# Maxima of a key chunk as one batch of four matmuls, and one pool of five PSUM banks

## The chip, the cores and the metric

The kernel runs on the 8 cores of one Trainium2 chip. Each core computes 256 of the 2048 query tokens (its own two tiles of 128) and recomputes keys and values for all tokens; the cores exchange nothing. The metric is the device time in microseconds of the slowest core. Each core has TensorE (PE, matmuls into the eight PSUM banks), VectorE (DVE), ScalarE (ACT), GpSimd (POOL) and SyncE (SP, which issues the DMAs here). Each engine works through its own instructions in order and waits for the others at semaphores.

## The reference, cut to what matters

```python
x = x_in                                                # 2048 x 256
x = attn(ln(x, g1, b1), ln(x, g1, b1), Wq1, Wk1, Wv1, Wo1, bo1) + x   # layer 1: 2048 keys
x = attn(ln(x, g2, b2), context, Wq2, Wk2, Wv2, Wo2, bo2) + x         # layer 2: 1601 keys, 192 wide
x = (a * gelu(gate)) @ Wf + bf + x                      # a, gate = split(ln(x, g3, b3) @ Wp + bp)

def attn(xq, xc, Wq, Wk, Wv, Wo, bo):                   # 16 heads of 64
    q, k, v = xq @ Wq, xc @ Wk, xc @ Wv
    return softmax(q k^T / 8) v @ Wo + bo
```

## The kernel before, in words

Two heads make a unit; units 0 to 7 are layer 1 (self-attention, 16 key tiles of 128) and units 8 to 15 layer 2 (cross-attention, 13 key tiles, the last of 65 keys). The order of work is written out by hand: `unit_jobs` (L101) puts jobs into the steps (key tiles) of a unit and `schedule` (L145) strings the units together, with jobs of their own before unit 0 and between units 7 and 8. Every engine walks through the same list `STEPS`.

A step of unit u on TensorE is: four matmuls of scores for its key tile (L528, L534: exact part and correction, two heads), then the jobs of the step, then, at every second step, the value products of two earlier tiles (L548, eight matmuls). ScalarE turns the scores into exponentials (L738), GpSimd adds them up (L501). The jobs of a step prepare the next unit T = u + 1: `q` projects its queries, `k` (four chunks of 512 keys in layer 1, 400 or 402 in layer 2) its keys, `v` two tiles of values for the next pair of units, `max` the maxima of the scores over the keys, `row` turns these maxima into a row that a DMA puts under the queries; `sum` and `y` finish unit u - 1.

A key chunk goes through several engines: six (layer 2: five) matmuls into a work bank (L603), two copies by ScalarE that round it to the high part (`hi_ready`, L775), two subtractions by VectorE for the low part, which read the bank once more and free it (L927), and DMAs by SyncE of the high part (L432). VectorE puts the low part off (`late`): in a step it first does the maxima of that step, then the low parts put off in the step before, then the rest.

For the maxima of a chunk TensorE makes four products (two query tiles i, two heads a), each with 64 rows of the array and up to 512 columns, and VectorE reduces each over its keys (L864). In the kernel before one `max` job is a pair of them (one query tile, two heads), so a chunk has two jobs, in two steps one after the other: steps 3 to 10 in units of layer 1, 2 to 9 in units of layer 2. Key jobs are in steps 1, 3, 5, 7 (layer 1) and 0, 2, 3, 5 (layer 2).

The eight PSUM banks are: two for scores, three for maxima used in turn (`max_banks`), one for the attention output, two for all other work (`work_banks`). Outside the units, the two scores banks serve as work banks too. `Counts` (L182) gives each job the bank, of those it may have, that was given out longest ago, and TensorE waits at the start of a job (L573) until the last reader of the bank's earlier content is through. The feed-forward stage at the end uses the maxima banks and the output bank for its hidden products.

## Time and profile before

| | us |
|---|---|
| median of 3 runs | 607.31 (606.54 to 608.09) |
| the profiled execution | 608.31 |
| its span on the slowest core (core 5) | 606.2 |
| spans of the eight cores | 602.2 to 606.2 |
| start to the first scores of unit 0 | 56.1 |
| first maxima of the layers' boundary to the first maxima of unit 8 | 340.4 to 363.0 |

The span is what the profiler saw on one core from its first to its last instruction; the execution's own time is about 2 us longer. PEclk, the granted clock of TensorE, is near full speed in most of the forty slices of the page; it is lower in the slices around 345 us and 580 us. A busy share says how much of the span an engine had an instruction under way. In the timeline a matmul's record lasts longer than the array needs for it, since the next one starts before its end; so distances from start to start are read. "x2" merges instructions of one kind that follow each other.

### The profile page before, as it was taken

How to read it: one execution, taken by the hardware profiler on the slowest of the kernel's cores; microseconds unless marked ns; L12 is line 12 of the kernel's file. 1: busy time of each engine (PE TensorE's matmuls, PEld its weight loads, DVE VectorE, ACT ScalarE, POOL GpSimd, SP SyncE). 2: the span in 40 equal slices, each digit the busy share in tenths (PEclk: the TensorE clock that was granted, in tenths of full speed). 3: DMA queues.
4: the chain of work that ended last, by engine and by line, in shares of the span. 5: the costliest groups of instructions: out<-in, count | busy, mean ns of one | idle time of the engine just before them, and what ended most of it. 6: DMA issues, size and time to landing. Idle time of an engine off the chain costs nothing.

```text
span 606.2 us, 9636 instructions; the slowest of 8 cores (602.2 to 606.2 us)
## 1 busy us (share of the span) xinstructions
PE 560.2 (92%) x3550; PEld 410.9 (68%) x3550; DVE 384.1 (63%) x671; ACT 291.5 (48%) x558; POOL 290.3 (48%) x228
## 2 busy tenths in 40 slices
PE   1689999999999999999999889999999999999468
PEld 1558676777767777676677676667776777666357
DVE  5875836658375673838644437587575847588944
ACT  1525546464554645545463444646464555544231
POOL 5420665545455554556681006575554636477300
PEclk9999999999999999999999869999999999999859
DMA  8421202022021311203100203213030302080000
GB/s 226 127 49 53 72 18 69 21 62 52 10 70 28 69 36 35 64 10 87 44 15 2 68 0 73 54 36 90 11 73 9 73 10 56 23 248 11 1 1 18
DMA packets 21052, 31.40 MB, mean 52 GB/s; under 512 B 3085, under 2 KB 13454, under 8 KB 20750
## 3 DMA queue, kind: packets, MB, share of 16 engines
q1 hardware_dynamic: 21006, 30.79, 19.6%
q8 instruction: 29, 0.48, 0.3%
q14 instruction: 17, 0.14, 0.1%
HBM read 15.53 MB, written 0.26 MB: 26 GB/s over the span
## 4 chain that ended last, share of the span: by engine, by line
PE 84%; DVE 8%; ACT 4%; DMA 2%; issue 2%; SPq 0%; DVEq 0%
PE attn_out L548 18%; PE work L603 13%; PE work L616 12%; PE scores L528 12%; PE max_scores L566 9%; PE scores L534 8%; PE work L653 2%; DMA v_sb<-x 2%; PE scores L616 2%; PE work L627 2%; PE max_scores L712 2%; PE work L645 1%; DVE part_max L864 1%; DVE xn_hi L849 1%; DVE xn_lo L851 1%
## 5 line engine op out<-in xcount | busy, mean ns | idle before, releaser
L501 POOL TENSOR_TENSOR sums<-sums,probs 128x512 f32<-128x512 f32 (+1 forms) x194 | 250.4, 1291 | 138.1 <-ACT probs L738 132.3
L738 ACT ACTIVATE probs<-scores 128x512 f32<-128x512 f32 (+1 forms) x232 | 136.5, 598 | 126.6 <-PE scores L534 121.7
L864 DVE TENSOR_REDUCE part_max<-max_scores 128x1 f32<-128x512 f32 (+2 forms) x256 | 149.2, 627 | 59.6 <-PE max_scores L566 57.6
L528 PE MATMUL scores<-q_hi,k_both 128*128 128x256 f32 (+1 forms) x464 | 134.6, 313 | 0.0
L548 PE MATMUL attn_out<-probs,v_sb 128*64 128x256 f32 (+1 forms) x928 | 126.2, 391 | 0.4 <-ACT probs L738 0.3
L534 PE MATMUL scores<-q_lo,k_one 65*128 65x256 f32 (+1 forms) x464 | 120.7, 283 | 0.7 <-DMA q_lo<-max_rows 0.7
L528 PEld LDWEIGHTS scores<-q_hi,k_both 128*128 128x128 f32 (+1 forms) x464 | 87.2, 188 | 48.1 <-issue 29.5
L775 ACT CAST k_both<-work 64x512 fp32r<-64x512 f32 (+2 forms) x122 | 64.9, 532 | 52.3 <-PE work L603 51.4
L534 PEld LDWEIGHTS scores<-q_lo,k_one 65*128 65x128 f32 (+1 forms) x464 | 87.4, 188 | 2.0 <-issue 0.9
L927 DVE TENSOR_TENSOR k_both<-work,k_both 64x512 fp32r<-64x512 f32 (+2 forms) x122 | 76.6, 628 | 19.0 <-ACT k_both L775 16.6
L548 PEld LDWEIGHTS attn_out<-probs,v_sb 128*64 128x64 f32 (+1 forms) x928 | 56.9, 136 | 42.8 <-issue 15.6
L501 POOL TENSOR_TENSOR sums<-probs 128x512 f32<-128x512 f32 x16 | 21.0, 1312 | 117.8 <-ACT probs L738 117.8
L566 PE MATMUL max_scores<-k_both,q_hi 64*128 64x512 f32 (+2 forms) x256 | 65.7, 481 | 6.1 <-ACT k_both L775 3.3
L787 ACT COPY v_sb<-work 128x512 f32<-128x512 f32 (+1 forms) x51 | 29.1, 573 | 55.9 <-PE work L616 55.8
L927 DVE TENSOR_TENSOR q_lo<-work,q_hi 64x256 fp32r<-64x256 f32 x30 | 12.6, 421 | 58.0 <-ACT q_hi L780 57.8
L566 PEld LDWEIGHTS max_scores<-k_both,q_hi 64*128 64x128 f32 x256 | 26.7, 189 | 27.8 <-ACT k_both L775 5.7
L616 PE MATMUL work<-w_v_parts,xn_hi 128*128 128x256 f32 x232 | 42.7, 286 | 0.0
L603 PE MATMUL work<-xn_hi,w_k 128*128 128x512 f32 x116 | 38.6, 414 | 0.0
L932 DVE RECIPROCAL sum_recip<-work 128x256 f32<-128x256 f32 x14 | 24.6, 1758 | 19.0 <-PE work L645 19.0
L616 PEld LDWEIGHTS work<-w_v_parts,xn_hi 128*128 128x128 f32 x232 | 33.6, 189 | 2.2 <-issue 2.2
L603 PE MATMUL work<-ctx_hi,w_k 128*128 128x400 f32 (+1 forms) x64 | 25.6, 400 | 0.0
L603 PEld LDWEIGHTS work<-xn_hi,w_k 128*128 128x128 f32 x116 | 19.7, 189 | 7.9 <-issue 5.3
(136 smaller groups left out, 654.7 us busy)
## 6 DMA issues: line engine op xcount, KB each, us to landing
k_one<-k_both SPq DMA_DIRECT2D x64, 128.0 KB, 2.3
k_one<-k_both SPq DMA_DIRECT2D x48, 100.0 KB, 2.2
w_qk<-wqk SPq DMA_DIRECT2D x16, 256.0 KB, 3.6
v_sb<-x SPq DMA_DIRECT2D x4, 512.0 KB, 9.5
w_v<-wv SPq DMA_DIRECT2D x8, 256.0 KB, 3.9
w_o<-wo SPq DMA_DIRECT2D x16, 128.0 KB, 2.1
v_sb<-wp SPq DMA_DIRECT2D x1, 2048.0 KB, 10.2
k_one<-k_both SPq DMA_DIRECT2D x16, 100.5 KB, 2.3
```

The source lines that it names most:

```text
L501: nc.gpsimd.tensor_tensor(acc, probs[0:rows, (g - 1) % RING, :] if t == 1 else acc, probs[0:rows, g % RING, :], ALU.add).then_inc(sums_add ...
L528: nc.tensor.matmul(dst, k_both[b][a][:, cut], q_hi[b][a][:, :], start=True, stop=False)
L534: last = nc.tensor.matmul(dst, k_one[b][a][:, cut], q_lo[b][:, a, :], start=False, stop=True)
L548: last = nc.tensor.matmul(out_bank[a * HALF:(a + 1) * HALF, 0:QUERIES], v_sb[0:m, Q % 2, t, col:col + HALF], probs[0:m, g % RING, a * QUER ...
L566: nc.tensor.matmul(max_banks[n % 3][:, 0:width], q_hi[T % 2][a][rows, i * P:(i + 1) * P], k_both[T % 2][a][rows, start:start + width], sta ...
L603: last = nc.tensor.matmul(work[:, 0:width], w_k[0:rows, part, :], src[0:rows, start:start + width], start=(n == 0), stop=(n == len(terms) ...
L616: last = nc.tensor.matmul(work[0:m, (t % 2) * QUARTER:(t % 2 + 1) * QUARTER], src[0:rows, t * P:t * P + m], w_v_parts[Q % 2][0:rows, part, :],
L738: nc.scalar.activation(probs[0:m, g % RING, :], score_banks[g % 2][0:m, :], ACT.Exp, scale=SCALE).then_inc(probs_ready, 1)
L775: last = nc.scalar.copy(k_both[T % 2][a][rows, start:start + width], work[rows, 0:width])
L787: nc.scalar.copy(v_sb[0:m, Q % 2, 2 * n:2 * n + tiles, :], work[0:m, 0:tiles * QUARTER].rearrange("p (t n) -> p t n", n=QUARTER)).then_inc ...
L864: nc.vector.tensor_reduce(part_max[:, a * Q_TILES + i, j:j + 1], max_banks[n % 3][:, 0:width], AX.X, ALU.max).then_inc(max_taken, 1)
L927: last = nc.vector.tensor_tensor(lo, work_of(job)[rows, 0:width], hi.bitcast(FP32), ALU.subtract)
```

## The change: a batch of four, and one pool of banks

One `max` job is now a whole chunk: four matmuls one after the other (both heads of query tile 0, both heads of query tile 1). In units of layer 1 the jobs are in steps 3, 5, 7 and 9, in units of layer 2 in steps 2, 4, 6 and 8; the odd steps of layer 2 and the even ones of layer 1 have none any more. The three maxima banks and the two work banks become one pool of five. Each of a batch's four matmuls and each other job takes a bank from this pool, the one given out longest ago; outside the units other jobs may also have the two scores banks, as before. VectorE's low part of a key chunk outside the units isn't put off any more but done at the key job's own place. Before the feed-forward stage TensorE waits for the readers of all seven banks.

```diff
@@ unit_jobs
-        for n, t in enumerate(range(3, 11) if layer == 0 else range(2, 10)):
-            slots[t].append(max_job(T, n))
+        for j, t in enumerate((3, 5, 7, 9) if layer == 0 else (2, 4, 6, 8)):
+            slots[t].append(("max", T, j))
@@ schedule, before unit 0
-             ("token_norm", 3), ("k", 0, 0), *parts("split", 2), *parts("turn", 3), max_job(0, 0), max_job(0, 1),
-             *parts("split", 3), ("k", 0, 1), max_job(0, 2), ("v", 0, 0), max_job(0, 3), ("k", 0, 2), max_job(0, 4),
-             ("v", 0, 1), max_job(0, 5), ("k", 0, 3), ("v", 0, 2), max_job(0, 6), ("v", 0, 3), max_job(0, 7),
+             ("token_norm", 3), ("k", 0, 0), *parts("split", 2), *parts("turn", 3), ("max", 0, 0),
+             *parts("split", 3), ("k", 0, 1), ("v", 0, 0), ("max", 0, 1), ("k", 0, 2), ("v", 0, 1),
+             ("max", 0, 2), ("k", 0, 3), ("v", 0, 2), ("v", 0, 3), ("max", 0, 3),
@@ schedule, between units 7 and 8
-            for n in range(2 * K_CHUNKS):
-                jobs += [max_job(u, n)] + (fill[10 + n // 3:11 + n // 3] if n % 3 == 2 else [])
-            jobs += [("row", u), *fill[12:]]
+            for j in range(K_CHUNKS):
+                jobs += [("max", u, j)] + (fill[10 + j:11 + j] if j < 3 else [])
+            jobs += [("row", u), *fill[13:]]
@@ new
+def max_parts(job):
+
+    return [("max", job[1], job[2], i, a) for i in range(Q_TILES) for a in range(2)]
@@ Counts
+            banks = range(POOL_BANKS + 2) if step.tile is None else range(POOL_BANKS)
+                    for part in max_parts(job):
+                        place += 1
+                        self.take(part, range(POOL_BANKS), place)
...
+    def take(self, job, banks, place):
+
+        bank = self.bank[job] = min(banks, key=lambda b: self.latest[b])
+        self.used[bank] += 1
+        self.latest[bank] = place
+        self.uses[job] = self.used[bank]
@@ banks
-        max_banks = [psum(f"max_scores{n}") for n in range(3)]
-        work_banks = [psum(f"work{n}") for n in range(2)] + score_banks
-        ff_banks = max_banks + [out_bank]
+        work_banks = [psum(f"work{n}") for n in range(POOL_BANKS)] + score_banks
+        ff_banks = work_banks[:3] + [out_bank]
@@ TensorE
-            def max_pair(job):
+            def max_scores(job):
+                _, T, j = job
...
+                pe.wait_ge(hi_ready, COUNTS.split["k", T, j] + 1)
+                for part in max_parts(job):
+                    i, a = part[3:]
+                    if uses[part] > 1:
+                        pe.wait_ge(taken(part), uses[part] - 1)
                     rows = slice(a * HALF, (a + 1) * HALF)
-                    nc.tensor.matmul(max_banks[n % 3][:, 0:width], q_hi[T % 2][a][rows, i * P:(i + 1) * P],
+                    nc.tensor.matmul(work_of(part)[:, 0:width], q_hi[T % 2][a][rows, i * P:(i + 1) * P],
                                      k_both[T % 2][a][rows, start:start + width],
                                      start=True, stop=True).then_inc(max_ready, 1)
...
-            for bank in range(2, 4):
-                used = max((uses[job] for job in uses if bank_of[job] == bank), default=0)
-                pe.wait_ge(work_taken[bank], used)
+            for bank in range(POOL_BANKS + 2):
+                pe.wait_ge(work_taken[bank], COUNTS.used[bank])
@@ VectorE
+                    for n, part in enumerate(max_parts(job)):
+                        i, a = part[3:]
+                        dve.wait_ge(max_ready, 4 * COUNTS.max_number[job] + n + 1)
+                        nc.vector.tensor_reduce(part_max[:, a * Q_TILES + i, j:j + 1], work_of(part)[:, 0:width], AX.X,
+                                                ALU.max).then_inc(taken(part), 1)
...
-                    if job[0] == "k":
+                    if job[0] == "k" and step.tile is not None:
                         late.append(job)
```

## Rows read from the trace of the kernel before

**Rows 1.** The page, busy us, share of the span and instructions of each engine.
```profile
PE 560.2 (92%) x3550; PEld 410.9 (68%) x3550; DVE 384.1 (63%) x671; ACT 291.5 (48%) x558; POOL 290.3 (48%) x228
```

**Rows 2.** Timeline, unit of layer 1: start us, us, what, idle before.
```profile
141.39 0.49 PE L566 MATMUL max_scores<-k_both,q_hi 64*128 64x512 f32 x2
...
143.51 1.17 ACT L775 CAST k_both<-work 64x512 fp32r<-64x512 f32 x2 [1.41 <-PE work L603]
...
143.67 0.28 PE L534 MATMUL scores<-q_lo,k_one 65*128 65x256 f32 x1
...
143.88 0.49 PE L566 MATMUL max_scores<-k_both,q_hi 64*128 64x512 f32 x2
...
144.31 1.08 PE L548 MATMUL attn_out<-probs,v_sb 128*64 128x256 f32 x8
144.41 1.29 DVE L864 TENSOR_REDUCE part_max<-max_scores 128x1 f32<-128x512 f32 x2 [0.57 <-PE max_scores L566]
...
145.73 1.39 DVE L927 TENSOR_TENSOR k_both<-work,k_both 64x512 fp32r<-64x512 f32 x2
...
146.00 0.49 PE L566 MATMUL max_scores<-k_both,q_hi 64*128 64x512 f32 x2
```

**Rows 3.** Timeline, scores and values with no maxima between.
```profile
273.78 0.28 PE L534 MATMUL scores<-q_lo,k_one 65*128 65x256 f32 x1
...
273.99 1.08 PE L548 MATMUL attn_out<-probs,v_sb 128*64 128x256 f32 x8
```

**Rows 4.** Timeline, first maxima at the boundary of the layers.
```profile
340.43 0.62 PE L566 MATMUL max_scores<-k_both,q_hi 64*128 64x400 f32 x3 [0.42 <-ACT q_hi L780]
...
341.93 1.66 PE L566 MATMUL max_scores<-k_both,q_hi 64*128 64x400 f32 x3 [0.87 <-DVE part_max L864]
```

**Rows 5.** Timeline, unit 9 of layer 2.
```profile
387.12 1.16 DVE L927 TENSOR_TENSOR k_both<-work,k_both 64x400 fp32r<-64x400 f32 x2 [0.16 <-ACT k_both L775]
...
387.19 0.45 PE L566 MATMUL max_scores<-k_both,q_hi 64*128 64x400 f32 x2
...
387.56 0.45 PE L603 MATMUL work<-ctx_hi,w_k 128*128 128x400 f32 x1
...
388.31 1.05 DVE L864 TENSOR_REDUCE part_max<-max_scores 128x1 f32<-128x400 f32 x2
...
390.15 0.29 PE L534 MATMUL scores<-q_lo,k_one 65*128 65x256 f32 x1
...
391.76 0.28 PE L528 MATMUL scores<-q_hi,k_both 128*128 128x256 f32 x1
```

**Rows 6.** Timeline, unit 7, a key job with no maxima ahead.
```profile
302.06 0.29 PE L534 MATMUL scores<-q_lo,k_one 65*128 65x256 f32 x1
...
303.09 0.28 PE L528 MATMUL scores<-q_hi,k_both 128*128 128x256 f32 x1
```

**Rows 7.** Timeline, unit 10, whose start has a weight split.
```profile
412.60 0.45 PE L603 MATMUL work<-ctx_hi,w_k 128*128 128x400 f32 x1
...
413.22 1.16 DVE L927 TENSOR_TENSOR k_both<-work,k_both 64x400 fp32r<-64x400 f32 x2
```

**Rows 8.** Timeline, the row job and first scores of the start.
```profile
53.09 0.27 PE L631 MATMUL scores<-ident,query_max 128*4 128x128 f32 x1
...
56.19 0.28 PE L534 MATMUL scores<-q_lo,k_one 65*128 65x256 f32 x1
```

**Rows 9.** Timeline, the row job of the boundary and unit 8's first maxima.
```profile
354.44 0.37 PE L631 MATMUL scores<-ident,query_max 128*4 128x128 f32 x1 [1.05 <-DVE query_max L868]
...
363.04 0.45 PE L566 MATMUL max_scores<-k_both,q_hi 64*128 64x400 f32 x2 [0.79 <-ACT k_both L775]
```

**Rows 10.** Windows: us, busy by engine, PEclk, DMA share, GB/s.
```profile
341.00:342.00 1.00, 0.13 (x2) 0.08 (x1) 0.97 (x3) 0.00 (x0) 0.00 (x0) 1.00 0.85 236
343.00:360.00 17.00, 15.29 (x54) 12.03 (x55) 6.45 (x14) 3.86 (x7) 0.00 (x0) 0.50 0.07 19
```

**Rows 11.** Timeline, feed-forward, the first wait for ctx_lo.
```profile
584.46 0.79 PE L712 MATMUL max_scores<-ctx_lo,xn_hi 128*128 128x256 f32 x2 [0.40 <-DVE ctx_lo L904]
```

More of the change, by code:

```diff
@@ L40 @@
 K_CHUNKS = 4
+POOL_BANKS = 5
 DIRECT_TILES = 3
@@ L186, in __init__ @@
         self.number, self.bank, self.uses, self.split, self.max_number = {}, {}, {}, {}, {}
-        self.turned, self.value_last = {}, {}
-        used = [0] * 4
-        between = True
+        self.value_last = {}
+        self.used = [0] * (POOL_BANKS + 2)
+        self.latest = list(range(-POOL_BANKS - 2, 0))
+        place = 0
         for step in steps:
-            between = step.tile is None
+            banks = range(POOL_BANKS + 2) if step.tile is None else range(POOL_BANKS)
             for job in step.jobs:
                 if job[0] == "max":
-                    self.max_number[job] = 2 * len(self.max_number)
+                    self.max_number[job] = len(self.max_number)
+                    for part in max_parts(job):
+                        place += 1
+                        self.take(part, range(POOL_BANKS), place)
                 if job[0] in WORK:
-                    n = self.number[job] = len(self.number)
-                    banks = range(4) if between else range(2)
-                    self.bank[job] = min(banks, key=lambda b: (self.last(b, n), b))
-                    used[self.bank[job]] += 1
-                    self.uses[job] = used[self.bank[job]]
+                    self.number[job] = len(self.number)
+                    place += 1
+                    self.take(job, banks, place)
                 if job[0] in SPLIT:
@@ L205, in __init__ @@
                     self.value_last[job[1]] = job
-    def last(self, bank, n):
-        return max((m for job, m in self.number.items() if m < n and self.bank.get(job) == bank), default=-1)
+    def take(self, job, banks, place):
[3 more added lines that the diff above has]
+        self.uses[job] = self.used[bank]
     def uses_before(self, bank, tile, steps):
@@ L371, in xattn_block @@
         max_ready = sem("max_ready")
-        max_taken = sem("max_taken")
         query_max_ready = sem("query_max_ready")
         work_ready = sem("work_ready")
-        work_taken = [sem(f"work_taken{n}") for n in range(4)]
+        work_taken = [sem(f"work_taken{n}") for n in range(POOL_BANKS + 2)]
         hi_ready = sem("hi_ready")
@@ L574, in work_job @@
                     pe.wait_ge(taken(job), uses[job] - 1)
-                if bank_of[job] >= 2 and unit_tiles > 0:
+                if bank_of[job] >= POOL_BANKS and unit_tiles > 0:
                     pe.wait_ge(probs_ready, unit_tiles)
@@ L855, in job_part @@
                 if kind == "max":
[L856 removed]
+                    _, T, j = job
                     width = LAYERS[layer_of(T)].max_chunks[j][1]
[L858 removed]
+                    if j == 0 and T > 0:
                         dve.wait_ge(query_max_ready, T)
[L861 to L867 removed]
+                    for n, part in enumerate(max_parts(job)):
[3 more added lines that the diff above has]
+                                                ALU.max).then_inc(taken(part), 1)
+                    if j == K_CHUNKS - 1:
+                        dve.wait_ge(taken(part), uses[part])
                         nc.vector.tensor_reduce(query_max[:, :], part_max[:, :, :], AX.X,
```

30 lines of the change are left out of this document (7 added, 23 removed).

## The prediction, made before the changed kernel ran

> **What bounds the kernel now.** I read the busy shares first: TensorE is busy for 92% of the span, VectorE for 63%, ScalarE and GpSimd for 48% each [rows 1]. So the time is TensorE's, plus the few places where it waits. Then I read the timeline of one attention unit of layer 1, to see what one pair of maxima costs TensorE. The two matmuls of a pair use different halves of the array and start together; a pair at 143.88 starts 0.21 us after the last scores matmul, and the values behind it start 0.42 us later [rows 2]. Without a pair, values start 0.21 us after the last scores matmul [rows 3]. A pair ahead of values therefore costs 0.63 - 0.21 = 0.42 us. Its own stream is shorter: at the layer boundary the third of three maxima in a row lengthens the group to 0.62 us [rows 4] from the 0.45 us of a pair [rows 5], so it starts 0.17 us after the first (400 columns), which scales to 0.21 us for 512. The rest of a pair's cost is the change into and out of the half-array form. Last I read the units of layer 2, for what VectorE does between two matmuls that will now share a bank.
>
> **The change, part by part.** The program's units are numbered 0 to 15 as in the code; M0 to M3 are the batches of maxima, k0 to k3 the key jobs, v a value job.
>
> *Layer 1, units 0 to 6.* Each chunk loses the pair in the even step, which stands ahead of values: -0.42. Its two matmuls join the pair of the odd step: +0.21. Seven units of four chunks: 28 x 0.21 = 5.9 us saved. Does a bank wait eat it? The pool is taken in a fixed turn of five, so each job gets the bank of the job five places before it. In layer 1 key jobs and batches of four alternate, so k2 gets k1's bank, and it comes free when VectorE has written the low part of k1. From a batch's start at 0: the key job starts at 0.21 + 0.42 = 0.63 and ends about 1.3 later; ScalarE's copy for it starts 2.12 after the pair in the old order (143.51 against 141.39), now 0.21 later at 2.33, and takes 1.17; the low part takes 1.39, so the bank is free at 4.9 to 5.0. The old period of a chunk is 146.00 - 141.39 = 4.61 us; the new one 4.40, and the next key job would start at 5.03 [rows 2]. The two are equal within 0.1 us. VectorE's own four reductions of 0.645 (2.6 us) fit ahead of that low part. I take 0; with a late wake-up of 0.1 at three jobs in seven units it would be +2.
>
> *Layer 2, units 8 to 14: what is saved.* Here a batch stands at an even step and the pair that goes stood at an odd one, ahead of a key job, a value job or scores. With a pair, last scores matmul to next scores takes 391.76 - 390.15 = 1.61 us [rows 5]; the same key job without one takes 303.09 - 302.06 = 1.03 [rows 6]. Saved 0.57 (I take it for the value jobs and the bare steps as well), less 0.17 for the joined pair: 0.40 x 28 = 11.2 us. Both ends: 0.21 if the exit were as cheap as in layer 1, 0.40 as read; 5.9 to 11.2.
>
> *Layer 2: what waits.* The order of takes in a unit is q, k0, M0 (four), k1, k2, M1 (four), k3, M2 (four), then a value job in units 10 to 13 and M3. Five places back:
> k1 gets k0's bank. M0 starts at 387.19; a key job behind it could start at 387.19 + 0.17 + 0.37 = 387.73, but k0's low part runs from 387.12 to 388.28 [rows 5]. With 0.05 to wake: 0.6 us, in seven units 4.2 us. In units 10 and 12 a weight split stands ahead of it on VectorE: k0's low part ends at 413.22 + 1.16 = 414.38, the key job could start at 412.60 + 0.17 [rows 7]: 1.1 us more each, 2.2 us.
> k3 gets k2's bank. k2's low part is held back on VectorE until M1's reductions are through (maxima go first in a step). From M1's start: the first reduction begins about 0.5 later (144.41 behind 143.88 [rows 2]), four take 2.1 (1.05 for two [rows 5]), the low part 1.16, so the bank is free at 3.8 with the wake-up. TensorE has by then: second pair 0.17, exit 0.37, values and the next scores 1.70 - 0.21 + 0.12 = 1.6 (144.31 to 146.00 [rows 2], less the entry into a pair); it stands at k3 at 2.15. Wait 1.7 us, in seven units 11.9 us. Everything on TensorE is behind it in order, so nothing covers it.
> The job behind M2 gets k3's bank. In units 10 to 13 that is a value job, in the same position: 1.7 us each, 6.8. In units 8, 9 and 14 it is M3, one scores block (0.57) later: 1.1 each, 3.3.
> Together 4.2 + 2.2 + 11.9 + 6.8 + 3.3 = 28.4 us of new waits. Bounds: if the waits are read 0.3 us too long at each of the 21, 22; they cannot be far longer, because every term is a row: 31.
>
> *Where neither trace nor sum is sharp.* At the start, three banks made the fourth of the first eight maxima wait, each later batch waited for ScalarE's copies, and key jobs' low parts stood behind maxima on VectorE. With five banks the low part goes at once, the first key job comes 1.3 us earlier, and two idle stretches of TensorE shrink. Laid out job by job with the durations above, the row job comes at about 48.8 instead of 53.09, and the first scores, 3.1 us behind it by the row's DMA [rows 8], at 51.9: -4.3 us. Bounds -1.5 (the first wait alone) and -5.5.
> At the boundary of the layers VectorE's sixteen reductions ran with gaps, because three banks were full: TensorE waits 0.87 us for one at 341.93 [rows 4]. With five they run back to back from 341.30, 16 x 0.53 = 8.5 us, and the row job comes at about 350.3 instead of 354.44; it has one value job behind it as cover instead of two. The first batch of unit 8 would then start at about 357.1 instead of 363.04 [rows 9], -5.9. But TensorE stands idle meanwhile, and the granted clock was 0.50 (the 1.2 GHz level) from 343 to 360, after a microsecond in which TensorE was busy for 0.13 us [rows 10]. After this change such a stretch comes at about 348 to 353 and so the low level reaches into unit 8. I take half: -3. Bounds 0 and -5.9.
> The feed-forward stage now waits for the last reader of all seven banks. Its third product waits for VectorE anyway [rows 11]; the first four matmuls begin about 0.9 us later and end about 0.2 after that point: +0.2, bounds 0 and 0.9. It is paid once.
> Semaphores on the max parts, the order of the DMAs and GpSimd's adds stay as they are: 0.
>
> *The sum.* -5.9 - 11.2 + 28.4 - 4.3 - 3.0 + 0.2 = +4.2 us. The profiled execution took 608.31 us with a span of 606.2; the median of three runs is 607.31, 1.0 lower. So 611.5 at a full clock.
>
> *A rule weighed.* VectorE is busy for 384 us of 606, so in total it has room [rows 1]. The Trainium skill (TensorEngine Tiling (Array Packing), PSUM Bottleneck) says that packing the array speeds up TensorE and not the emptying of PSUM, which can then set the pace. By a total the rule would change nothing, since VectorE's work is the same before and after; the banks' turn is what makes it bite here, in bursts.
>
> **The clock.** A wait of 1.7 us leaves TensorE about as thin, for its surroundings, as it was at 341, where the clock fell; the waits are 13 of that length (seven at k3, four at value jobs, two at k1). Whether it falls in layer 2 no row shows. At the low level TensorE is slower, but then VectorE is early and the wait shrinks. A stretch at the low level costs 1 to 2 us net, by a pair's stream of 0.17 that becomes 0.33 and the waits it swallows. I take one or two such stretches in the forecast, +2: **613.5 us**.
>
> **The rivals.**
> *Faster.* The same waits, but the savings at their upper ends: 0.40 per chunk in layer 1 too (+5.3 more saved), 5.5 at the start, 5.9 at the boundary, no low clock. Then 607.3 + 28.4 - 22.4 - 5.5 - 5.9 = 602 us. The place that decides is k3's wait: with savings in full the change pays as soon as a unit of layer 2 waits for less than about 4.8 us in all. For it: entry and exit costs are very steady in the trace. Against it: in layer 1 the values pay the entry cost themselves [rows 3].
> *No change*, where boundary and start give all and the forecast's other terms hold: 607 to 609.
> *The clock falls at most long waits.* Thirteen stretches at about 1 to 1.5 us, and the boundary gives 0: 611.5 + 3 + 13 to 16 = about 628; with half of them 621. For it: the row at 341. Against it: the scores and values around a wait are dense.
> *The batch doesn't stream.* If the second pair had to leave and enter anew, nothing is saved in the units: 611.5 + 17.1 = 629. Against it: the three in a row at 340.43 [rows 4].
>
> **How the numbers follow.** Forecast 0.52 (609.5 to 617), clock falls 0.17, no streaming 0.03, no change 0.10, faster 0.18. 0.3% is 1.8 us, about what a measurement of this kernel tells from no change. Slower by more than that: 0.52 + 0.17 + 0.03 = 0.72. The range for 8 in 10: from 602.5, which takes in most of the faster case, to 622, which leaves out the far end of the clock's case. The likeliest case alone: 609.5 to 617.
>
> **What would show it.** In the profile after: in units 0 to 6 a unit shorter by 0.8 us; in units 8 to 14 TensorE idle ahead of the key matmuls and value matmuls, released by VectorE's low part, 0.6, 1.7 and 1.7 (or 1.1) us per unit, and each of these units longer by 1.6 to 3.6 us; first scores near 52; the row job of the boundary about 4 us closer to the first batch there. The forecast is wrong if TensorE doesn't wait at k3, if layer 1's units don't get shorter, or if the granted clock is 0.5 within layer 2.

## The result: slower by 1.2%, and where each part of it stands

The changed kernel took 614.82 us (median of 5 runs; 613.74 is the fastest) against 607.83 us for the kernel before in the same session (606.54 to 608.44). The ratio is 1.0117, 95% interval 1.0098 to 1.0136. (A program on eight cores has a slower state, whatever the kernel; its runs, such as one of 668.67 us here, are left out of every ratio.)

The page of the changed kernel, from its span (slowest core 7) to the chain of waits by engine; after it the same two lines of the chain for the kernel before:

```profile
span 613.6 us, 9636 instructions; the slowest of 8 cores (608.0 to 613.6 us)
PE 543.5 (89%) x3550; PEld 404.8 (66%) x3550; DVE 379.9 (62%) x671; ACT 290.8 (47%) x558; POOL 291.1 (47%) x228
PEclk9999999999999999997899799979999999989859
PE 71%; DVE 18%; ACT 5%; issue 3%; DMA 2%; SPq 0%; DVEq 0%; ACTq 0%
```
```profile
PE 84%; DVE 8%; ACT 4%; DMA 2%; issue 2%; SPq 0%; DVEq 0%
```

TensorE is busy for 16.7 us less than in [rows 1] and yet the span is 7.4 us longer: the work became shorter and the waits grew by more. The chain says for whom: VectorE's share went from 8% to 18%. Three dips in PEclk are new, in the 19th and 20th slices (about 285 us), in the 27th (from 399 us) and in the 36th (from 537 us).

The span by stage, each measured from one unit's first scores to the next one's, on the slowest core of either trace (core 5 before, core 7 after). The predicted column is the prediction's own terms, sorted by stage; together they are, up to rounding, the +4.2 of its sum:

| stage | before | after | measured | predicted |
|---|---|---|---|---|
| start to the first scores | 56.1 | 48.6 | -7.5 | -4.3 |
| units 0 to 5 | 212.9 | 208.2 | -4.7 | -5.0 |
| unit 6 | 31.0 | 33.4 | +2.4 | -0.8 |
| unit 7 and the boundary | 57.9 | 52.6 | -5.3 | -3.0 |
| unit 8 | 24.1 | 27.7 | +3.6 | +1.8 |
| unit 9 | 26.0 | 27.9 | +1.9 | +1.8 |
| unit 10 | 29.4 | 35.5 | +6.1 | +3.5 |
| unit 11 | 28.3 | 30.4 | +2.1 | +2.4 |
| unit 12 | 29.4 | 32.7 | +3.3 | +3.5 |
| unit 13 | 28.3 | 30.4 | +2.1 | +2.4 |
| unit 14 | 25.0 | 28.3 | +3.3 | +1.8 |
| unit 15 and the end | 58 | 58 | +0.1 | +0.2 |
| low clock, wherever it falls | | | (in the rows above) | +2 |

These add up to +7.4 measured and +6.2 predicted. The start differs between the cores of one execution by 2.6 us after and 4.7 us before; the median of the eight went from 53.9 to 48.7, -5.2.

In the lines of the changed kernel L571 is a batch of maxima, L608 a key job and L621 a value job of TensorE; L868 are VectorE's reductions of the maxima and L931 its low parts; L779 is ScalarE's copy of the keys.

**Layer 1.** The timeline of unit 5, changed kernel (start us, us, what, idle before):

```profile
267.24 1.39 DVE L931 TENSOR_TENSOR k_both<-work,k_both 64x512 fp32r<-64x512 f32 x2 [0.44 <-ACT k_both L779]
268.09 0.72 PE L571 MATMUL work<-k_both,q_hi 64*128 64x512 f32 x4
...
268.74 0.72 PE L608 MATMUL work<-xn_hi,w_k 128*128 128x512 f32 x2
...
272.50 0.73 PE L571 MATMUL work<-k_both,q_hi 64*128 64x512 f32 x4
```

A chunk's period is 272.50 - 268.09 = 4.41 us, where [rows 2] had 4.61 and 4.40 was predicted. The batch streams as four. The key job starts 0.65 after it; the low part whose bank it takes ends at 268.63, so bank and TensorE are ready within 0.1 us of each other, as the prediction had it. Only in unit 0 does a key job wait, k1 for the low part of k0 (0.51 us in this line), and unit 0 gained 0.2 us and not 0.84:

```profile
55.79 0.72 PE L608 MATMUL work<-xn_hi,w_k 128*128 128x512 f32 x2 [0.51 <-DVE k_both L931]
```

**Layer 2.** Unit 9, the unit of [rows 5]:

```profile
375.62 1.16 DVE L931 TENSOR_TENSOR k_both<-work,k_both 64x400 fp32r<-64x400 f32 x2 [0.15 <-ACT k_both L779]
375.69 0.64 PE L571 MATMUL work<-k_both,q_hi 64*128 64x400 f32 x4
376.83 0.45 PE L608 MATMUL work<-ctx_hi,w_k 128*128 128x400 f32 x1 [0.51 <-DVE k_both L931]
...
380.65 0.99 ACT L779 CAST k_both<-work 64x400 fp32r<-64x400 f32 x2 [0.32 <-PE work L608]
...
381.02 0.64 PE L571 MATMUL work<-k_both,q_hi 64*128 64x400 f32 x4
381.51 2.02 DVE L868 TENSOR_REDUCE part_max<-work 128x1 f32<-128x400 f32 x4 [1.29 <-PE work L571]
...
383.56 1.16 DVE L931 TENSOR_TENSOR k_both<-work,k_both 64x400 fp32r<-64x400 f32 x2
...
384.77 0.45 PE L608 MATMUL work<-ctx_hi,w_k 128*128 128x402 f32 x1 [1.41 <-DVE k_both L931]
...
390.20 0.64 PE L571 MATMUL work<-k_both,q_hi 64*128 64x402 f32 x4 [1.04 <-DVE k_both L931]
```

Read the second wait from its end: the key job k3 starts at 384.77, when the low part of k2 is through (383.56 + 1.16 = 384.72); that one stood behind M1's four reductions (381.51 to 383.53) although ScalarE had its input ready at 380.65 + 0.99 = 381.64. The three waits are 0.5, 1.4 and 1.0 us as the records have it (idle from the modelled end of the matmul before), and 0.6, 1.6 and 1.1 from the start that would have been natural. The source view of the key projections over layer 2 sums up their share:

```profile
its engine sat idle before it (us, times) until:
  DVE k_both L931: 15.4, 14
```

Value jobs wait another 5.7 us in 4 and the last batches 3.0 us in 3 for the same writer: 24.1 us over 21 waits, where the prediction counted 28.4 from start to start. The number of waits is the predicted one.

**The boundary**, whose rows before are [rows 4, 9]:

```profile
332.78 0.63 PE L571 MATMUL work<-k_both,q_hi 64*128 64x400 f32 x3 [0.40 <-ACT q_hi L784]
...
335.89 5.88 DVE L868 TENSOR_REDUCE part_max<-work 128x1 f32<-128x400 f32 x12 [0.23 <-PE work L571]
...
342.12 0.27 PE L636 MATMUL scores<-ident,query_max 128*4 128x128 f32 x1 [2.23 <-DVE query_max L872]
```

Twelve of the sixteen reductions run back to back, and the row job comes 9.3 us behind the first maxima instead of 14.0. The wait for it grew from 1.05 to 2.23 us, as the prediction said of the missing cover.

**The clock.** Windows of core 7 (us, busy us by engine, granted clock, DMA share, GB/s):

```profile
284.00:296.00 12.00, 10.72 (x41) 7.29 (x41) 2.86 (x5) 2.52 (x5) 4.41 (x4) 0.57 0.10 33
346.00:348.00 2.00, 2.00 (x7) 1.72 (x7) 0.00 (x0) 0.87 (x4) 0.00 (x0) 0.50 0.00 0
370.50:398.30 27.80, 23.57 (x155) 16.36 (x153) 18.27 (x31) 13.12 (x27) 17.40 (x14) 1.00 0.18 44
406.00:408.00 2.00, 2.00 (x9) 1.10 (x10) 0.90 (x3) 0.97 (x2) 0.19 (x1) 0.50 0.43 161
540.00:545.00 5.00, 4.34 (x19) 3.47 (x21) 1.47 (x4) 1.58 (x3) 1.87 (x2) 0.66 0.88 346
```

Ahead of unit 15 the granted clock falls to 0.50, the 1.2 GHz level, in four places on this core: at unit 6's longest wait (284.8 us, and it stays down into unit 7, to 295), at the boundary (343 to 350 us; the kernel before had it too, for 17 us, [rows 10]), at the wait of unit 10 that ends at 404.8 us, and at a wait of 1.42 us in unit 14 (from 540.8 us). Unit 9 has three waits and keeps the full clock. On core 7 such stretches cost 2.2 us in unit 6 (33.4 against 31.2 on core 1, the only one that kept its clock there), 2.1 us in unit 7 (52.6 against 50.5 on cores where the stretch of unit 6 ended with it), 2.8 in unit 10 (35.5 against 32.65 on core 6, the only one that kept its clock there) and 1.4 in unit 14. On the other cores, where the stretch is shorter, one costs its unit mostly 1.3 to 1.6 us.

**Unit 6** has a wait that the prediction did not have. Changed kernel, then the kernel before:

```profile
276.80 9.50 POOL L506 TENSOR_TENSOR sums<-sums,probs 128x512 f32<-128x512 f32 x7 [1.78 <-ACT probs L742]
...
280.09 0.85 DVE L853 CAST w_k<-w_qk 128x256 fp32r<-128x256 f32 x1
...
280.98 1.44 DVE L855 TENSOR_TENSOR w_k<-w_qk,w_k 128x256 fp32r<-128x256 f32 x1
...
282.34 1.74 DVE L936 RECIPROCAL sum_recip<-work 128x256 f32<-128x256 f32 x1
...
284.12 1.06 DVE L939 TENSOR_TENSOR o_norm<-o_raw,sum_recip 128x256 f32<-128x256 f32 x1
285.28 2.04 PE L658 MATMUL work<-w_o,o_norm 128*128 128x256 f32 x4 [2.06 <-issue]
```
```profile
293.26 0.28 DVE L849 CAST w_k<-w_qk 128x256 fp32r<-128x256 f32 x1
...
293.58 0.42 DVE L851 TENSOR_TENSOR w_k<-w_qk,w_k 128x256 fp32r<-128x256 f32 x1
...
294.37 5.39 POOL L501 TENSOR_TENSOR sums<-sums,probs 128x512 f32<-128x512 f32 x4 [1.40 <-ACT probs L738]
294.81 1.76 DVE L932 RECIPROCAL sum_recip<-work 128x256 f32<-128x256 f32 x1 [0.80 <-PE work L645]
...
296.60 0.68 DVE L935 TENSOR_TENSOR o_norm<-o_raw,sum_recip 128x256 f32<-128x256 f32 x1
297.38 1.10 PE L653 MATMUL work<-w_o,o_norm 128*128 128x256 f32 x4 [0.60 <-issue]
```

The same split of key weights takes 0.85 + 1.44 us where seven of GpSimd's adds run beside it without a gap, and 0.28 + 0.42 where GpSimd pauses. It stands ahead of the reciprocal and of o_norm, which are late by that much, and TensorE waits 2.06 us for o_norm instead of 0.60 ("issue" here stands for the wait, since the profile shows no releaser). The low clock begins in that wait. Core 1 has the same wait of 2.06 us and no low clock; its unit 6 takes 31.2 us, 0.1 more than before.

### The profile page after: what moved, and what is told of

It reads as the page before. It is cut to its first block, busy times and chain, and to the rows that moved or that the text cites. A ratio compares the mean times of both kernels' runs of the same rounds, so it can differ in the third digit from the quotient of the medians.

```text
span 613.6 us, 9636 instructions; the slowest of 8 cores (608.0 to 613.6 us)
## 1 busy us (share of the span) xinstructions
PE 543.5 (89%) x3550; PEld 404.8 (66%) x3550; DVE 379.9 (62%) x671; ACT 290.8 (47%) x558; POOL 291.1 (47%) x228
## 4 chain that ended last, share of the span: by engine, by line
PE 71%; DVE 18%; ACT 5%; issue 3%; DMA 2%; SPq 0%; DVEq 0%; ACTq 0%
PE attn_out L554 14%; PE work L608 11%; PE work L621 11%; PE scores L534 10%; PE scores L540 7%; DVE part_max L868 6%; PE work L571 5%; DVE k_both L931 5%; ACT q_hi L784 3%; PE work L658 2%; PE work L632 2%; DMA v_sb<-x 2%; PE work L716 2%; PE scores L621 2%; PE work L650 1%
## 5 line engine op out<-in xcount | busy, mean ns | idle before, releaser
L868 DVE TENSOR_REDUCE part_max<-work 128x1 f32<-128x512 f32 (+2 forms) x256 | 143.9, 625 | 40.3 <-PE work L571 38.9
L534 PE MATMUL scores<-q_hi,k_both 128*128 128x256 f32 (+1 forms) x464 | 136.1, 316 | 0.0
L554 PE MATMUL attn_out<-probs,v_sb 128*64 128x256 f32 (+1 forms) x928 | 128.9, 397 | 0.4 <-ACT probs L742 0.3
L540 PE MATMUL scores<-q_lo,k_one 65*128 65x256 f32 (+1 forms) x464 | 122.8, 287 | 1.9 <-DMA q_lo<-max_rows 1.9
L534 PEld LDWEIGHTS scores<-q_hi,k_both 128*128 128x128 f32 (+1 forms) x464 | 88.9, 192 | 48.4 <-issue 35.7
L779 ACT CAST k_both<-work 64x512 fp32r<-64x512 f32 (+2 forms) x124 | 66.0, 533 | 73.7 <-PE work L608 72.8
L931 DVE TENSOR_TENSOR k_both<-work,k_both 64x512 fp32r<-64x512 f32 (+2 forms) x124 | 78.0, 629 | 35.3 <-ACT k_both L779 33.8
L540 PEld LDWEIGHTS scores<-q_lo,k_one 65*128 65x128 f32 (+1 forms) x464 | 89.3, 192 | 3.6 <-issue 2.3
L931 DVE TENSOR_TENSOR q_lo<-work,q_hi 64x256 fp32r<-64x256 f32 x32 | 13.5, 421 | 63.3 <-ACT q_hi L784 63.1
L571 PE MATMUL work<-k_both,q_hi 64*128 64x512 f32 (+2 forms) x256 | 45.1, 422 | 3.7 <-DVE k_both L931 3.0
L608 PE MATMUL work<-xn_hi,w_k 128*128 128x512 f32 x120 | 40.5, 419 | 0.9 <-DVE k_both L931 0.5
L621 PE MATMUL work<-w_v_parts,xn_hi 128*128 128x256 f32 x224 | 40.8, 285 | 0.0
L608 PE MATMUL work<-ctx_hi,w_k 128*128 128x400 f32 (+1 forms) x64 | 26.9, 420 | 15.4 <-DVE k_both L931 15.4
L621 PEld LDWEIGHTS work<-w_v_parts,xn_hi 128*128 128x128 f32 x224 | 32.5, 189 | 2.3 <-DVE k_both L931 2.2
L571 PEld LDWEIGHTS work<-k_both,q_hi 64*128 64x128 f32 x256 | 20.2, 186 | 13.8 <-issue 3.9
L608 PEld LDWEIGHTS work<-xn_hi,w_k 128*128 128x128 f32 x120 | 20.5, 191 | 11.9 <-DVE k_both L931 8.8
```

Of the source, the lines that this page charges most:

```text
L534: nc.tensor.matmul(dst, k_both[b][a][:, cut], q_hi[b][a][:, :], start=True, stop=False)
L540: last = nc.tensor.matmul(dst, k_one[b][a][:, cut], q_lo[b][:, a, :], start=False, stop=True)
L554: last = nc.tensor.matmul(out_bank[a * HALF:(a + 1) * HALF, 0:QUERIES], v_sb[0:m, Q % 2, t, col:col + HALF], probs[0:m, g % RING, a * QUER ...
L571: nc.tensor.matmul(work_of(part)[:, 0:width], q_hi[T % 2][a][rows, i * P:(i + 1) * P], k_both[T % 2][a][rows, start:start + width], start= ...
L608: last = nc.tensor.matmul(work[:, 0:width], w_k[0:rows, part, :], src[0:rows, start:start + width], start=(n == 0), stop=(n == len(terms) ...
L621: last = nc.tensor.matmul(work[0:m, (t % 2) * QUARTER:(t % 2 + 1) * QUARTER], src[0:rows, t * P:t * P + m], w_v_parts[Q % 2][0:rows, part, :],
```

## The experiments

Times are medians; each ratio is against the kernel before on the same chip (607.6 to 608.6 us), with its 95% interval. "Units" are medians over the cores without low clock, unless said otherwise.

| kernel | us | ratio | interval |
|---|---|---|---|
| changed kernel | 614.82 | 1.0117 | 1.0098 to 1.0136 |
| e1 low parts first | 594.54 | 0.9772 | 0.9736 to 0.9808 |
| e2 key jobs elsewhere | 595.4 | 0.9791 | 0.9741 to 0.9840 |
| e3 pairs in the pool | 621.19 | 1.0217 | 1.0176 to 1.0259 |
| e4 batches, but pairs in layer 2 | 601.26 | 0.9888 | 0.9849 to 0.9928 |
| e5 batches with 3 banks | 663.87 | 1.0920 | 1.0894 to 1.0945 |
| e6 three moves on e1 | 603.8 | 0.9926 | 0.9904 to 0.9947 |
| e7 weight splits to step 1 | 610.84 | 1.0048 | 1.0032 to 1.0064 |
| e8 kernel before, low parts first | 631.0 | 1.0376 | 1.0352 to 1.0401 |
| e9 e1 and splits in step 12 | 586.14 | 0.9640 | 0.9605 to 0.9674 |
| e10 e2 and splits in step 12 | 587.76 | 0.9659 | 0.9630 to 0.9688 |
| e11 kernel before, splits moved | 608.28 | 1.0009 | 0.9991 to 1.0028 |
| e12 short adds in unit 6 | 611.1 | 1.0040 | 1.0019 to 1.0062 |

**Is it the order on VectorE that TensorE waits for? (e1, e2)** The first leaves TensorE's program and the banks alone and only turns two loops of VectorE:

```diff
@@ VectorE, in a step
-                for job in maxima:
-                    job_part(job)
                 if maxima or step.tile is not None:
                     for job in late:
                         job_part(job)
                     late = []
+                for job in maxima:
+                    job_part(job)
```

> The changed kernel, but in a step that has both, VectorE does the low parts put off from the step before ahead of the maxima. Only steps 4 and 6 of layer 2's units have both. My theory (k3 and the job behind M2 wait for a bank whose low part stands behind four reductions): both waits go, about 1.6 us at k3 in seven units, 1.6 at the value job in four, 1.1 at M3 in three, 21 us, and 2 to 4 us of low clock in layer 2 with them: 614.8 - 23 = 590 to 594 us, units 9, 11 and 13 about 25.2, 27.2 and 27.2 us long. Rival (VectorE is simply too slow for a burst of four reductions; its work is the same here): units of layer 2 within 0.5 us of the changed kernel's 27.9 and 30.4, 612 to 615 us.

Measured: 594.54 us, half a microsecond above the expected range. Unit 9 is 25.6, units 11 and 13 are 27.1, unit 14 is 24.7; 10 and 12 are 29.35, and 30.9 with a low stretch, which four cores still have in unit 10 and all eight in unit 12, where k1's wait of 1.6 us is left. The second experiment leaves VectorE's order and gives each low part a step without maxima:

```diff
-        for j, t in enumerate((1, 3, 5, 7) if layer == 0 else (0, 2, 3, 5)):
+        for j, t in enumerate((1, 3, 5, 7) if layer == 0 else (0, 2, 4, 6)):
```

> The changed kernel, but in layer 2's units the key jobs stand in steps 0, 2, 4 and 6, each behind a batch, so that batches and key jobs alternate as in layer 1 and each key job's bank was last that of the key job before it. VectorE's order is the changed kernel's. My theory: the waits at k3 and behind M2 go as with the swapped order, the wait at k1 stays, and each of the two moved key jobs pays 0.2 us for standing behind a batch: 591 to 596 us. Rival (VectorE too slow for the burst): 612 to 615 us.

Measured: 595.4 us; units 9, 11 and 14 are 25.5, 27.4 and 24.5. Two edits that share nothing but the place of the low part on VectorE take away 20.3 and 19.4 us. The rival, a VectorE too slow for the burst, expected 612 to 615 us from both and is ruled out. The waits at k3 and behind M2 are shown to be that place, and both kernels are faster than the kernel before.

**What is the pool worth alone, and the batch alone? (e3, e4, e5)** e3 has the pool of five with pairs as before:

```diff
-            for j, t in enumerate((3, 5, 7, 9) if layer == 0 else (2, 4, 6, 8)):
-                slots[t].append(("max", T, j))
+            for n, t in enumerate(range(3, 11) if layer == 0 else range(2, 10)):
+                slots[t].append(("max", T, n // 2, n % 2))
```

> The pool of five banks alone: maxima in pairs, in the steps and places of the kernel before. My theory: the start and the boundary of the layers keep most of their gain (3 to 5 us each), units of layer 1 are as long as before (36.1, 36.2), and units of layer 2 get about 0.7 us longer, since k3 has k2's bank here too but only two reductions ahead of the low part: 602 to 608 us. Rival (the gains at start and boundary come from the batches, not from the banks): 607 to 613 us.

Measured: 621.19 us, a miss. Units of layer 1 became 1.8 to 2.1 us longer, which was expected nowhere, and the start kept 53.2 us (median of the cores). The timeline of a layer-1 unit shows why:

```profile
224.34 0.68 DVE L872 TENSOR_REDUCE part_max<-work 128x1 f32<-128x512 f32 x1
225.06 1.39 DVE L935 TENSOR_TENSOR k_both<-work,k_both 64x512 fp32r<-64x512 f32 x2
...
226.50 0.50 PE L625 MATMUL work<-w_v_parts,xn_hi 128*128 128x256 f32 x2 [0.68 <-DVE k_both L935]
```

With pairs, the low part of a key job is put off into the next step, whose own pair is reduced first (to 225.02); the job five places on, here a value job, needs the bank 0.7 us before it is free. The kernel before is spared that, since its pairs have banks of their own. Key jobs wait in the same way. So the pool by itself is a loss.

e4 has the batches at the start, in layer 1 and at the boundary, and the pairs in layer 2's units only:

> The changed kernel, with pairs in steps 2 to 9 as before in layer 2's units, batches everywhere else. My theory: start, layer 1 and boundary as in the changed kernel (about -5, -3, -4 us against before), layer 2 as in the kernel with pairs in the pool (+0.7 us a unit): 598 to 603 us. Rival (what is lost in layer 2 is due to the pool, not to the batches): 612 us and more.

Measured: 601.26 us, with layer 1 as in the changed kernel, and layer 2's units 26.5, 30.35, 29.5, 30.34, 29.5 and 25.6 for 9 to 14: still 0.5 to 1.2 us over the kernel before. Its trace shows 3.7 us of waits for low parts there, at one pair of maxima in each unit (2.6) and at value jobs (1.1), which is e3's reason; that it makes up the whole excess is not shown. The total is in the expected range, and outside layer 2's units (start, layer 1, boundary) the medians of the cores add up to about 15 us less than before, where the prediction gave 13.2.

e5 is the kernel before with batches of four, but with three banks for maxima and two for the rest:

> The kernel before with the batches of the change but its own banks: three for maxima in turn, two for work. The fourth matmul of each batch needs the first one's bank. My theory (a batch is only worth its saving with four banks free for it): from the first matmul 0.53 until VectorE starts, 0.65 (0.53 in layer 2) for the reduction, 0.1 to wake, less the 0.2 at which it would have come: about 1.0 us more per batch, 56 in the units, less the 17 us saved by batching there: 640 to 655 us. Rival (the third and fourth matmul would have been hidden behind each other's entry cost anyway, the pool is of no use): 600 to 610 us.

Measured: 663.87 us; the direction was right, the size 9 us short. The waits by line say it plainly (us in total, times, longest):

```profile
PE max_scores L566 <- DVE part_max L865: 42.9, 64, 2.2
```

There are 64 batches and 64 such waits: the fourth matmul of every batch waits for the first bank. A batch of four is worth something only where four banks are free at once, which is what the pool is for.

**Is "low parts first" simply a better order? (e8)** The same two loops turned in the kernel before:

> The kernel before with VectorE's low parts ahead of the maxima and nothing else. My theory (in the kernel before no bank waits for a low part that stands behind maxima, so the order is worth nothing): 606 to 609 us, units 9, 11 and 13 as before within 0.3 us. Rival (the order is a gain by itself, and the first experiment's 20 us are not the banks'): 590 to 603 us.

Measured: 631.0 us, slower by 3.8%, a miss. Layer 1's units became 2.7 us longer.

```profile
PE max_scores L566 <- DVE part_max L864: 10.3, 25, 0.9
```

In the kernel before these waits are 2.2 us in 5. With three banks for maxima it is the reductions that free the scarce bank, and the low part ahead of them, which itself waits 1.2 to 1.6 us for ScalarE's copy in this trace, makes them late. Three times in a unit of layer 1 the second matmul of a pair starts 0.89 us after the first instead of with it. Which of the two goes first depends on whose bank is needed first. That is what the change turned round, and it left VectorE's order as it was.

**Unit 6 and the weight splits (e6, e7, e9 to e12).** e6 put three moves on top of e1: k1 ahead of M0 in step 2 of layer 2, the splits of value weights (units 10, 12) in step 1, and unit 6's split of key weights in step 13.

> The changed kernel with four shifts: VectorE's low parts ahead of maxima (as in the first experiment); in step 2 of layer 2's units the key job ahead of the batch, so it no longer waits for k0's low part; the split of the value weights of layer 2 in step 1, behind k0's low part; unit 6's split of key weights in step 13 instead of 10. My theory: against the first experiment's 594.5, 0.6 us less in seven units, 1.1 less in units 10 and 12, 1 to 2 less in unit 6, and without waits over 1 us no low clock in layer 2 outside the start of unit 8, 3 less: 583 to 587 us, units 9, 11 and 13 about 25.0, 26.5 and 26.5. Rival (the low clock in units 10 and 12 comes with the value work, not with waits): it stays there and the time is 586 to 590.

Measured: 603.8 us, 9 us worse than e1: a miss by 17. Unit 9 was 26.5 instead of 25.6, unit 10 33.4 to 34.7.

```profile
374.62 1.16 DVE L931 TENSOR_TENSOR k_both<-work,k_both 64x400 fp32r<-64x400 f32 x2
375.83 0.45 PE L608 MATMUL work<-ctx_hi,w_k 128*128 128x400 f32 x1 [1.32 <-DVE k_both L931]
```

I had moved one job and not counted the others' places again: with k1 ahead of M0, k2 is five places behind k1 and not behind a maximum, and k1's low part stands behind M0's reductions. In units 10 and 12 the split in step 1 (1.38 + 1.65 us beside GpSimd's adds) stands ahead of all that, and k2 waits up to 4.1 us. Unit 6 did go to 29.8 us. e7 has the two moves of splits alone:

> The changed kernel with only the two weight splits moved: unit 6's split of key weights from step 10 to 13, layer 2's split of value weights from step 0 to 1. My theory: unit 6, 32.6 us on most cores, waits at its y job because that split runs ahead of the reciprocal on VectorE; it goes to 30 to 30.5, and its low clock goes. In units 10 and 12 k1 waits 1.0 us less and the clock falls less often: 34.2 to 31.6 to 33.2. Together 606 to 611 us. Rival for unit 6 (TensorE has no work to fill its last steps, whatever VectorE does): it stays at 31 or more.

Measured: 610.84 us, within the range, but only unit 6 went as expected: it is 29.77 us and its low clock is gone. Without low clock units 10 and 12 take 33.25 us, 0.6 more than the changed kernel's 32.65, where a fall was expected; their medians fell from 34.2 only because fewer cores have the low clock there. In step 1 the split stands between k0's low part and the reductions of M0 and takes 1.39 + 1.65 us beside GpSimd's adds instead of 0.43 + 0.69: k1 waits 0.5 us instead of 1.6, but k2 now waits 0.8 us for a reduction. e9 and e10 move it a whole unit's end ahead instead, on top of e1 and of e2:

```diff
-    wv = {2: 2, 4: 3, 6: 4, 7: 5, 10: 6, 12: 7}.get(u)
+    wv = {2: 2, 4: 3, 6: 4, 7: 5, 9: 6, 11: 7}.get(u)
...
-        slots[0] += [("wv", wv), ("load_wv", wv + 1)]
+        slots[0 if layer == 0 else 12] += [("wv", wv), ("load_wv", wv + 1)]
...
-        slots[10].append(("wk", u + 2))
+        slots[13 if u == 6 else 10].append(("wk", u + 2))
```

> The changed kernel with VectorE's late low parts ahead of the reductions of their step, unit 6's split of its key weights in step 13 rather than 10, and layer 2's splits of value weights (units 10 and 12) moved from step 0 of their unit to step 12 of the unit ahead. Theory (VectorE's place in the step is what TensorE waits for, and the weight splits are a load of the same kind that must not stand ahead of the first reductions of a unit): unit 6 takes 29.8 us, units 9, 11, 13 and 14 take 25.6, 27.1, 27.1 and 24.7, and units 10 and 12 fall from 29.35 (30.9 with low clock) to 28.1 to 28.4; the time is 585 to 588 us. Rival (the splits only wait elsewhere, as they did when they were moved to step 1): units 10 and 12 stay at 29.3 or above, and the time is 590 to 593 us.

> The changed kernel with the key jobs of layer 2 in steps 0, 2, 4 and 6, VectorE's order as in the changed kernel, and the same two moves of the splits (unit 6's key weights to step 13, layer 2's value weights to step 12 of the unit ahead). Theory: units 9, 11 and 14 take 25.5, 27.4 and 24.5 us, units 10 and 12 about 28.5 against 29.7, unit 6 29.8; the time is 585 to 589 us. Rival (the splits only wait elsewhere): units 10 and 12 stay at 29.6 or above, and the time is 591 to 594 us.

Measured: **586.14 us** and 587.76 us, 3.6% and 3.4% faster than the kernel before. In e9 units 10 and 12 are 28.3, and the same within 0.1 us on all eight cores; no unit between 0 and 14 but the boundary has low clock. Unit 9 of e9, and its waits by line:

```profile
373.72 1.16 DVE L931 TENSOR_TENSOR k_both<-work,k_both 64x400 fp32r<-64x400 f32 x2 [1.45 <-ACT k_both L779]
374.91 2.02 DVE L868 TENSOR_REDUCE part_max<-work 128x1 f32<-128x400 f32 x4
375.25 0.35 PE L608 MATMUL work<-ctx_hi,w_k 128*128 128x402 f32 x1
...
379.53 1.09 PE L571 MATMUL work<-k_both,q_hi 64*128 64x402 f32 x4
```
```profile
PE work L608 <- DVE k_both L931: 4.1, 8, 0.5
```

The low part ends at 374.88, and k3 starts at 375.25 without a wait; the 15.9 us of key jobs waiting for that line fell to 4.1, one of 0.5 in each unit at k1. What is left beside it is 0.4 us within M3 (1.09 us for four matmuls instead of 0.64). e11 asks whether the splits' new places help by themselves:

> The kernel before with nothing of the change, only the two moves of weight splits: unit 6's key weights in step 13 rather than 10, and layer 2's value weights (units 10 and 12) in step 12 of the unit ahead. It tells how much of the gain of the best version belongs to the moves and how much to batches in a pool of five. Theory (the splits hurt where a bank's low part stands behind them, and the pairs with their own banks hardly wait for it): units 10 and 12 fall from 29.35 to about 28.4, as long as units 11 and 13, and unit 6 from 31.0 to 30.5; the time is 604 to 606 us, so that 18 us of the best version's gain are the change's with its waits removed. Rival (the gain of the moves is the same here): 599 to 601 us.

Measured: 608.28 us, ratio 1.0009: no difference, and units 10 and 12 stay at 29.35, unit 6 at 31.03. Both expectations were wrong for the units. The kernel before did not wait behind the splits at all, so none of the 22 us between it and e9 is there without batches in a pool of five; in units 10 and 12 the moves pay only where a shared bank stands behind the split.

e12 tests the cause of unit 6's length, with the order left alone. GpSimd adds up only 16 of 512 columns for eight key tiles of unit 6, so the sums of exponentials are incomplete and its output is not the kernel's:

```diff
-                nc.gpsimd.tensor_tensor(acc, probs[0:rows, (g - 1) % RING, :] if t == 1 else acc,
-                                        probs[0:rows, g % RING, :], ALU.add).then_inc(sums_added, 1)
+                wide = slice(0, 16 if u == 6 and 5 <= t <= 12 else BANK)
+                nc.gpsimd.tensor_tensor(acc[:, wide], probs[0:rows, (g - 1) % RING, wide] if t == 1 else acc[:, wide],
+                                        probs[0:rows, g % RING, wide], ALU.add).then_inc(sums_added, 1)
```

> The changed kernel, where GpSimd's adds of key tiles 5 to 12 of unit 6 are made on 16 columns instead of 512 (those sums of exponentials are incomplete); all semaphores, VectorE's and TensorE's instructions and their order stay. It asks what makes unit 6 long. Theory (VectorE's split of key weights is slow because GpSimd's adds run beside it, and it stands ahead of the reciprocal, whose product TensorE waits for): the split takes 0.28 and 0.42 us again instead of 0.85 and 1.44, TensorE waits about 0.5 us for the product instead of 2.06, the low clock at 285 us goes, and unit 6 takes 29.8 to 30.4 us; the time falls by 1 to 3 us, to 612 to 614. Rival (the split's length has another cause, or the unit's length has): the split stays at 2.3 us in all, unit 6 at 31.2 to 33.4, and the time at 614 to 616.

Measured: 611.1 us, and unit 6 is 29.4 us on all eight cores, both a little below the theory's 612 to 614 and 29.8 to 30.4.

```profile
281.56 0.22 POOL L507 TENSOR_TENSOR sums<-sums,probs 128x16 f32<-128x16 f32 x1 [1.12 <-ACT probs L743]
...
282.55 0.29 DVE L854 CAST w_k<-w_qk 128x256 fp32r<-128x256 f32 x1
...
282.87 0.43 DVE L856 TENSOR_TENSOR w_k<-w_qk,w_k 128x256 fp32r<-128x256 f32 x1
...
285.49 0.42 DVE L940 TENSOR_TENSOR o_norm<-o_raw,sum_recip 128x256 f32<-128x256 f32 x1
```
```profile
284.00:296.00 12.00, 11.65 (x82) 8.57 (x80) 5.44 (x7) 6.27 (x12) 7.31 (x6) 1.00 0.19 51
```

Without the long adds beside them the same VectorE instructions take 0.29, 0.43 and 0.42 us instead of 0.85, 1.44 and 1.06, and the granted clock over 284 to 296 us is 1.00 instead of 0.57. TensorE's wait for the product is 0.35 us instead of 2.06. The cause of unit 6 is shown: neither e7 nor e12 has its wait or its low clock.

## Why the prediction came out as it did

The direction, the mechanism and most of the sum held: +6.2 us over the span was forecast and +7.4 measured. But the small difference is partly luck, since terms that missed have both signs.

- **The waits of layer 2** held. They stand where they were placed (k1, k3, the job behind M2), in the predicted number and length, and units 9, 11, 12 and 13 are within 0.3 us of their terms. e1 and e2 show the cause by removing them.
- **The savings of layer 2** (0.40 a chunk) held with them: in e9, where only the waits at k1 and within M3 are left, 25.95 - 1.6 + 0.6 + 0.4 = 25.4 stands against a unit 9 of 25.6.
- **Layer 1** held as a mechanism: the period is 4.41 us, and units 1 to 5 gained 0.7 to 1.2 us. The step that took nothing for bank waits in all 28 chunks failed at unit 0, where k1 does wait (0.51 us).
- **Unit 6 is the step that failed outright**: -0.84 us forecast, +2.4 measured; +0.1 on core 1, whose clock stayed up, so about 1 us of the miss is the wait and 2.2 the low clock at it. The prediction put GpSimd's adds at 0 because they "stay as they are", and so moved the work of layer 1 against TensorE's and VectorE's own order and never against GpSimd's. The new phase laid a split of weights beside an unbroken run of adds, it took 2.3 us instead of 0.7, and o_norm's product was late. e7 (split elsewhere) and e12 (adds cut short) both take that away.
- **The clock** was taken as one or two stretches in layer 2, +2 us. The term was mis-sized: it fell at unit 6 as well, and on core 7 costs 6.3 us in units 7, 10 and 14, three times the term, besides 2.2 in unit 6; on a median core units 6, 10 and 12 lose about 1.5 us each, 4.6 together. From unit 9 to 14 a core has one to four stretches, so it was right that the clock does not fall at most of the thirteen waits. But the prediction also names a granted clock of 0.5 within layer 2 as a sign that the forecast is wrong. That sign came, and it contradicts the prediction's own +2, which assumes such stretches.
- **The start** (-4.3) came to -5.2 on the median core and -7.5 between the two slowest ones, and **the boundary with unit 8** (-3.0 + 1.8 = -1.2) to -1.7 on core 7, but -3.8 on cores whose clock was up through most of unit 7. Half of the boundary's gain was taken off for the clock; the low stretch there turned out short (about 7 us on core 7, ended by 350, against 17 us before, [rows 10]), so nearer to the full -5.9 would have been right. On core 7 these two came out 3.7 us below their terms; unit 6 (3.2) and the clock in units 10 and 14 (4.2 where 2 was taken) came out 5.4 above. That the one made up for most of the other is the luck. The start's -4.3 was laid out job by job without rows for each job, so it can't be told which of its parts was too small.
- **Of the rivals**, "faster" kept the same waits, about 4 us per unit of layer 2 and so under its limit of 4.8, and needed every saving at its upper end and a full clock. Start and boundary came near those ends; layer 1 did not (units 0 to 5 gained 4.7 us, where 0.40 per chunk would be 9.6), and the clock fell. "The batch doesn't stream" is refuted by the 0.65 from a batch to its key job.

The rule weighed ahead of the result holds in one form and not in the other. The trace of the changed kernel has VectorE at 62% of the span and TensorE waiting 24 us for the banks that it frees. The Trainium skill (TensorEngine Tiling (Array Packing), PSUM Bottleneck) says that packing speeds up TensorE but not the emptying of PSUM, which may then become the bottleneck. The trace agrees for bursts of a few us, not for VectorE's total: e1 took 20 us away by another order of work, with no less work for VectorE.

## What to carry to other kernels

When banks are pooled and given out in turn, write down for every job which job had its bank before it, which engine reads that one last, and what stands ahead of that read on its engine; that reader must go first, and each moved job means counting again. A batch pays if all its banks are free at its start (e5 against the changed kernel: 49 us). And if an edit shifts the phase of one engine against the others, look at every engine that shares something with it, also where no semaphore ties them.

## What the runs showed of the hardware

In unit 6 VectorE's instructions with both operands in SBUF, and its cast from SBUF to SBUF, took 2.5 to 3.4 times as long beside GpSimd's unbroken adds: 1.44 us instead of 0.42, 1.06 instead of 0.42, 0.85 instead of 0.28. e12 shows the dependence by cutting the adds to 16 columns. How much is lost depends on the moment: the same product of o_norm took 0.68 us beside the adds of the kernel before. The Trainium skill (SBUF — State Buffer, SBUF: two separate sides) says that GpSimd's operations and those of VectorE that read two SBUF inputs, or run in a two-port mode, share one pair of ports, which the one that starts first locks for its whole instruction. The trace agrees: what each instruction takes more (1.0, 0.6 and 0.6 us) is less than one add (9.50 us for seven), as a wait for the end of one would be, and the reciprocal, which reads PSUM, takes no more (1.74 us against 1.76).

The granted clock can fall to 0.50 in a stretch where TensorE waits for only 1.4 to 1.6 us and is otherwise dense: unit 10 of the changed kernel has it at k1's wait on seven of eight cores, while core 6, which kept its clock, waits just as long at the same place. Core 7, then core 6:

```profile
404.84 0.70 PE L608 MATMUL work<-ctx_hi,w_k 128*128 128x400 f32 x1 [1.57 <-DVE k_both L931]
```
```profile
401.02 0.45 PE L608 MATMUL work<-ctx_hi,w_k 128*128 128x400 f32 x1 [1.57 <-DVE k_both L931]
```

A unit with one short stretch mostly takes 1.3 to 1.6 us more. In e9, whose longest wait for a low part is 0.5 us, units 0 to 14 keep the full clock on every core except at the boundary. Why one core keeps its clock where the others lose it stays open, and no run asked it.
